# Two transformer layers on eight cores: halved first sections, a bias product on TensorE, probability copies on ScalarE, and the second MLP's first units inside the second attention

## The chip, the cores and the metric

The kernel runs on all 8 cores of one Trainium2 chip. Each core has its own engines: TensorE (PE in the rows; PEld is its weight load), VectorE (DVE), ScalarE (ACT), GpSimd (POOL) and SyncE (SP), which issues the DMAs. The metric is the device time in microseconds (us) of the slowest core. The batch of 16 sequences is split over the cores, two for each, and the cores exchange nothing.

## The reference

Two layers are applied to x (16 x 256 x 512, f32). Cut to what matters here:

```python
# layer 0: attention with 16 heads of 32, modulated by the condition, then an MLP
gamma1, gamma2, scale1, scale2, shift1, shift2 = split(silu(cond) @ Wada.T + bada)
h = layernorm(x) * (scale1 + 1) + shift1
q, k, v = h @ Wqkv.T + [q_bias, 0, v_bias]
qn, kn = q / |q| * sm, k / |k|
x = x + (softmax(qn @ kn.T + mask) @ v @ Wproj.T + bproj) * gamma1
x = x + (gelu((layernorm(x) * (scale2 + 1) + shift2) @ Wfc1.T + bfc1) @ Wfc2.T + bfc2) * gamma2
# layer 1: rotary attention with 8 query heads of 64 on one key and value head, then a gated MLP
h = x * rsqrt(mean(x**2) + eps) * ln1_w * (1 + cond @ ln1_tw.T)
q, k, v = rope(h @ Wq.T), rope(h @ Wk.T), h @ Wv.T
x = x + softmax(q @ k.T / 8) @ v @ Wo.T
h = x * rsqrt(mean(x**2) + eps) * ln2_w * (1 + cond @ ln2_tw.T)
x = x + (silu(h @ Wg.T) * (h @ Wu.T)) @ Wd.T
```

## The kernel before

A core holds 512 tokens: NB = 2 sequences b of 256, or TT = 4 tiles t of 128. Every big product is done as three f32r products (`split_products`, lines 155 to 157): each operand is split into a high part (a rounded copy, on ScalarE, line 130 for weights) and a low part (the difference, on VectorE, line 135). Weights stream in pieces of 1024 columns through a ring of 9 slots; a piece is loaded by SyncE when the piece 9 places before it has been used.

Each engine has its own program, written out by hand in order, and an instruction waits on semaphores. TensorE's results go to four shared banks `psF`, taken in turn in the order of the list `USES`, and to four banks `psS` (also called `psD`) that hold attention scores or the sums of an MLP's second product.

The stages, in order:

- Opening. The condition's sections (blocks of `Wada`: SCALE1, SHIFT1, GAMMA1 and so on, 1 MB each) are multiplied with silu(cond) two at a time: `section_rows` (line 781), a copy of the rows by VectorE (`take_rows`, line 1211), four transposes (`section_turn`, line 790) and a sum (`take_sections`). Pack 0 gives the scale and shift of the first normalisation. `modulate` (ScalarE), `second_pair` and `low_h` (VectorE) make the high and low parts hh and hl of the modulated h; q, k and v follow, and `keep_busy` (line 385) has TensorE multiply zeros while it waits.
- First attention: a loop of STEPS0 = 19 steps u, 50 to 126 us. In a step, VectorE takes the row maxima of two pairs of heads (`score_max0`, line 1296) and the reciprocals of the step before; ScalarE does the exponentials (line 604); GpSimd scales the probabilities (`even_two`, line 486); TensorE transposes them (`transposes_two`, line 855), and the result is copied out of its bank by `take_two`: the even unit on ScalarE (line 621), the odd one on VectorE (line 1323). Every second step ends in the product with v (`values0`, line 876). FILL0[u] lists what TensorE does besides in step u: the last q, k, v tiles, further sections ("rows", "turn", "gamma") and the output projection of tiles 0 and 1 ("out"). `A0_SPLITS` says in which step a weight piece is split.
- The projection's bias is added on GpSimd: `gamma_bias` (line 499) and `bias_tile` (line 506) in the steps BIASES0; `scale_output` (line 1341) and `add_scaled` (line 1345) on VectorE then add the projection times gamma1 to x.
- First MLP, 126 to 232 us: per chunk j of 128 hidden units, a product, gelu, split and a second product. Its first and last chunks go in units of one sequence b.
- Second attention: 11 steps, 240 to 282 us; FILL1 places the output projection tiles ("out1") 0 and 1 in steps 6 and 8, tiles 2 and 3 follow the loop. `transposes_h` (line 806), `modulate` (line 566) and `low_h` (line 1199) make h for the second MLP.
- Second MLP, 288 to 425 us: the hidden chunks 0 and 1 run in halves into `psS` (`gate_and_up_half`), then chunk after chunk, with the second product three chunks behind.

## Time and profile before

| | us |
|---|---|
| median of 3 runs | 429.43 (429.35 to 430.63) |
| the profiled execution | 430.43 |
| its span on the slowest core, from the first to the last instruction | 428.6 |
| TensorE busy in the span | 396.6 (93%) |
| VectorE, ScalarE, GpSimd busy | 250.2 (58%), 198.6 (46%), 98.1 (23%) |

The span of the profiled execution is 1.8 us shorter than its time: what lies around the instructions. Busy time of TensorE is modelled from its pipelined products, so that two products overlap in it. A row of an operation gives the engine, the line of the kernel, what was written and read, the shape, and in brackets how long the engine had been idle and what ended that.

### The profile page before, as it was taken

Reading aid. Unit: us, or ns where it says so; the run is one execution under the profiler, and the core shown is the slowest. Engines: PE = TensorE matmul, PEld = TensorE weight load, DVE = VectorE, ACT = ScalarE, POOL = GpSimd, SP = SyncE. Lnnn points to the kernel's source line nnn. Section 1 sums busy time; section 2 is a strip of 40 time slices with the busy share of each in tenths; the row PEclk is TensorE's granted clock in tenths of the full one; section 3 lists DMA queues with packets and bytes.
Section 4 is the critical chain, followed back from the end, with each engine's and each line's share of the span. In section 5 each row is a group of like instructions: output and inputs, shape, how many; then the busy total and the mean of one; then the engine's idle time right before and its main releaser. Section 6 shows DMA issues by size and latency. Waiting matters only on the chain.

```text
span 428.6 us, 6367 instructions; the slowest of 8 cores (425.5 to 428.6 us)
## 1 busy us (share of the span) xinstructions
PE 396.6 (93%) x2306; PEld 312.8 (73%) x2306; DVE 250.2 (58%) x590; ACT 198.6 (46%) x435; POOL 98.1 (23%) x90
## 2 busy tenths in 40 slices
PE   5599979999589999999999979889999999999997
PEld 4478755556369988888888756669888888888875
DVE  0589799998967376422578698554534424333322
ACT  2345476987735476633134588313524223423220
POOL 0111247786731700000012577310000000000000
PEclk9699999999779999999999999999999999999999
DMA  8994184640004113223205040002334143130002
GB/s 222 294 329 178 58 238 161 193 141 3 1 2 147 39 61 109 93 93 88 86 2 196 2 147 2 1 2 99 98 98 132 31 134 98 49 99 1 0 2 99
DMA packets 10703, 40.99 MB, mean 96 GB/s; under 512 B 1192, under 2 KB 1320, under 8 KB 9520
## 3 DMA queue, kind: packets, MB, share of 16 engines
q1 hardware_dynamic: 10672, 40.58, 29.7%
q8 instruction: 19, 0.31, 0.3%
q14 instruction: 12, 0.10, 0.1%
HBM read 39.52 MB, written 1.06 MB: 95 GB/s over the span
## 4 chain that ended last, share of the span: by engine, by line
PE 70%; DVE 7%; DMA 6%; POOL 6%; issue 5%; ACT 4%; SPq 0%; ACTq 0%; POOLq 0%; DVEq 0%
PE psF L155 14%; PE psF L157 14%; PE psF L156 14%; PE psS L155 8%; PE psS L157 8%; PE psS L156 8%; POOL prob_sb L486 5%; DMA x_sb<-x 3%; DMA ring_raw<-projT 2%; ACT prob_sb L613 2%; PE psF L806 2%; DMA gamma_sb<-gamma_rows 1%; PE psF L996 1%; DVE ring_low L135 1%; ACT ring_high L130 1%
## 5 line engine op out<-in xcount | busy, mean ns | idle before, releaser
L156 PE MATMUL psF<-hl_sb,ring_high 128*128 128x512 f32 (+1 forms) x200 | 73.5, 367 | 0.0
L157 PE MATMUL psF<-hh_sb,ring_low 128*128 128x512 f32 (+1 forms) x200 | 73.4, 367 | 0.0
L155 PE MATMUL psF<-hh_sb,ring_high 128*128 128x512 f32 (+1 forms) x200 | 73.4, 367 | 0.0
L135 DVE TENSOR_TENSOR ring_low<-ring_raw,ring_high 128x1024 fp32r<-128x1024 f32 (+1 forms) x53 | 66.8, 1270 | 7.1 <-ACT ring_high L130 7.0
L130 ACT ACTIVATE ring_high<-ring_raw 128x1024 fp32r<-128x1024 f32 (+1 forms) x53 | 54.6, 1043 | 18.4 <-DMA ring_raw<-qkvT 15.3
L155 PE MATMUL psS<-ring_high,uh 128*128 128x512 f32 x112 | 44.5, 398 | 0.2 <-DVE ring_low L135 0.2
L157 PE MATMUL psS<-ring_high,ul 128*128 128x512 f32 x112 | 44.3, 396 | 0.0
L156 PE MATMUL psS<-ring_low,uh 128*128 128x512 f32 x112 | 44.3, 396 | 0.0
L486 POOL TENSOR_TENSOR prob_sb<-prob_sb,rd_sb 128x512 f32<-128x512 f32 x32 | 38.3, 1215 | 26.2 <-DVE rd_sb L1310 26.2
L155 PE MATMUL psF<-ring_high,hh_sb 128*128 128x512 f32 (+1 forms) x104 | 40.5, 390 | 2.6 <-DVE hl_sb L1333 1.0
L1362 DVE TENSOR_TENSOR act<-psF,gate 128x512 f32<-128x512 f32 x14 | 9.7, 691 | 56.7 <-PE psF L157 56.7
L156 PEld LDWEIGHTS psF<-hl_sb,ring_high 128*128 128x128 f32 x200 | 37.5, 188 | 7.2
L155 PEld LDWEIGHTS psF<-hh_sb,ring_high 128*128 128x128 f32 x200 | 37.5, 188 | 7.1
L157 PEld LDWEIGHTS psF<-hh_sb,ring_low 128*128 128x128 f32 x200 | 37.5, 188 | 6.9
L474 POOL TENSOR_TENSOR rstd_sb<-var_sb,minus_half_sb 128x1 f32<-128x1 f32 x16 | 10.5, 655 | 132.7 <-DVE var_sb L1171 91.2
L157 PE MATMUL psF<-ring_high,hl_sb 128*128 128x512 f32 (+1 forms) x104 | 39.2, 377 | 0.0
L156 PE MATMUL psF<-ring_low,hh_sb 128*128 128x512 f32 (+1 forms) x104 | 39.1, 376 | 0.0
L604 ACT ACTIVATE prob_sb<-prob_sb,nmax_sb 128x256 f32<-128x256 f32 x64 | 31.7, 498 | 9.6 <-DVE nmax_sb L1296 9.6
L662 ACT ACTIVATE act<-psF,small_sb 128x256 f32<-128x256 f32 (+1 forms) x22 | 12.5, 569 | 42.2 <-PE psF L157 42.2
L675 ACT ACTIVATE uh<-act 128x512 fp32r<-128x512 f32 x16 | 10.1, 633 | 44.7 <-DVE act L1362 44.7
L155 PEld LDWEIGHTS psF<-ring_high,hh_sb 128*128 128x128 f32 x104 | 19.6, 189 | 8.4 <-DVE hl_sb L1333 1.4
L1357 DVE TENSOR_TENSOR ul<-act,uh 128x256 fp32r<-128x256 f32 (+1 forms) x18 | 9.4, 525 | 27.2 <-ACT uh L665 26.9
(158 smaller groups left out, 725.4 us busy)
## 6 DMA issues: line engine op xcount, KB each, us to landing
ring_section<-WadaT SPq DMA_DIRECT2D x6, 1024.0 KB, 15.6
ring_raw<-fc1T SPq DMA_DIRECT2D x8, 512.0 KB, 5.0
ring_raw<-fc2T SPq DMA_DIRECT2D x8, 512.0 KB, 5.0
ring_raw<-gateT SPq DMA_DIRECT2D x8, 512.0 KB, 4.4
ring_raw<-upT SPq DMA_DIRECT2D x8, 512.0 KB, 3.8
ring_raw<-downT SPq DMA_DIRECT2D x8, 512.0 KB, 3.9
ring_raw<-qkvT SPq DMA_DIRECT2D x6, 512.0 KB, 17.4
x_sb<-x SPq DMA_DIRECT2D x4, 256.0 KB, 14.4
```

Of the source, the lines that this page charges most:

```text
L130: act.activation(self.high[n % RING][:, 0:width], self.raw[n % RING][:, 0:width], ACT.Copy).then_inc(self.high_ready, 1)
L135: dve.tensor_tensor(self.low[n % RING][:, 0:width], self.raw[n % RING][:, 0:width], self.high[n % RING][:, 0:width].bitcast(F32), ALU.subt ...
L155: pe.matmul(out, stat[0], mov[0], start=first, stop=False)
L156: pe.matmul(out, stat[0], mov[1], start=False, stop=False)
L157: return pe.matmul(out, stat[1], mov[0], start=False, stop=last)
L474: pool.tensor_tensor(rstd[:, t:t + 1], var[:, t:t + 1], minus_half[:, 0:1], ALU.pow).then_inc(rstd_ready, 1)
L486: pool.tensor_tensor(p, p, rd[:, first:first + 2, qc:qc + 1].to_broadcast([P, 2, L]), ALU.mult).then_inc(a0.even_ready, 1)
L604: ins = act.activation(prob[:, slot, qc, :], prob[:, slot, qc, :], ACT.Exp, scale=-1.0, bias=nmax[:, slot, qc:qc + 1], accum_out=den[:, sl ...
L662: act.activation(act32[:, n % 2, own], unit_bank(n), ACT.Gelu_apprx_tanh, bias=b1[:, j:j + 1]).then_inc(m0.act_ready, 1)
L675: act.activation(m.parts[j % len(m.parts)][0], act32[:, j % 2, :], ACT.Copy).then_inc(m.uh_ready, 1)
L1357: dve.tensor_tensor(low[:, own], act32[:, n % 2, own], high[:, own].bitcast(F32), ALU.subtract).then_inc(m0.ul_ready, 1)
L1362: dve.tensor_tensor(act32[:, j % 2, :], hidden_bank("up", j), gate[:, j % 2, :], ALU.mult).then_inc(m1.act_ready, 1)
```

## The change

- The first two sections are loaded as halves: each half holds columns 0 to 255 (or 256 to 511) of both SCALE1 and SHIFT1, so that one half gives scale and shift of two of the four feature blocks. x tiles 0 and 1 are issued before them, and the third qkv piece before the q and v biases.
- The projection's bias becomes a product on TensorE of a matrix of ones with the bias's high and low rows. The six GpSimd operations for it go; GpSimd adds the scaled projection of tiles 0 and 1 to x in steps 12 and 15 (`add_residual`), which VectorE did.
- Nine odd units of `take_two` move from VectorE to ScalarE (COPIES_ON_ACT).
- FILL0 is set out anew: sections earlier, both turns in steps 8 and 11 instead of 16 and 18, the output tiles in steps 12 and 14 instead of 10 and 12; from step 2 on a step's scores come before its fills (FILLS_FIRST); the projection's weight pieces are split in steps 4 and 5 instead of 2 and 6.
- In the second attention the projection tile 1 moves from step 8 to 7, h of sequence 0 is made for tiles 0 and 1 in step 9, and the gate and up products of chunks 0 and 1 for sequence 0 are done in step 10, ahead of projection tiles 2 and 3. The second MLP then goes on in units (UNITS1): chunk 2 for sequence 0, the second products of chunks 0 and 1 for sequence 0 with the transposes of sequence 1 between, chunks 0 to 2 for sequence 1, and so on. One more piece (of down) is split in the attention.

```diff
-HALVES0, HALVES1 = 4, 2
+HALVES0, HALVES1, DOWNS1 = 4, 3, 2
-BIASES0 = (8, 9, 10, 12, 14, 16)
-FILL0 = [[("k", 3)], [], [("v", 2)], [("v", 3)], [("rows", 1)], [("gamma",)], [], [("rows", 2)], [], [("rows", 3)], [("out", 0)],
-         [], [("out", 1)], [], [], [], [("turn", 2)], [], [("turn", 3), ("h", MLP0, 0, 0), ("h", MLP0, 0, 1)]]
-RESIDUALS0 = {11: [("add", 0)], 13: [("stats", 0), ("add", 1)], 15: [("stats", 1)]}
-FILL1 = [[("qa", 3)], [], [], [], [], [], [("out1", 0)], [], [("out1", 1)], [], []]
+FILL0 = [[("k", 3)], [], [("v", 2), ("rows", 1)], [], [("v", 3)], [], [("rows", 2), ("gamma",)], [], [("turn", 2)], [("rows", 3)],
+         [], [("turn", 3)], [("out", 0)], [], [("out", 1)], [], [], [], [("h", MLP0, 0, 0), ("h", MLP0, 0, 1)]]
+RESIDUALS0 = {13: [("stats", 0)], 16: [("stats", 1)]}
+FILL1 = [[("qa", 3)], [], [], [], [], [], [("out1", 0)], [("out1", 1)], [],
+         [("h", MLP1, 0, 0), ("h", MLP1, 0, 1)], [(kind, 0, j) for j in range(2) for kind in ("gateb", "upb")]]
+UNITS1 = [(j, b) for b in range(NB) for j in range(HALVES1)] + [(j, None) for j in range(HALVES1, NJ)]
-FILLS_FIRST = 4
+FILLS_FIRST = 2
+COPIES_ON_ACT = (1, 3, 5, 7, 9, 13, 17, 21, 31,)
+def on_act(h):
+    return h % 2 == 0 or h in COPIES_ON_ACT
+ADDS0 = (12, 15)
...
-BUSY = {("rows", 0): 6, ("second", 0): 8, ("q", 0): 8, ("qa", 0): 6, ("o1", 7): 6}
+BUSY = {("half", 0): 18, ("q", 0): 8, ("qa", 0): 6}
...
-        A0_SPLITS = {2: proj_pieces[0], 6: proj_pieces[1]} | {(8, 13, 14, 15, 17)[i]: n for i, n in enumerate(fc1_first)}
-        A1_SPLITS = {1: gated_first[0], 2: gated_first[1], 3: gated_first[2], 4: gated_first[3]}
+        A0_SPLITS = {4: proj_pieces[0], 5: proj_pieces[1]} | {(12, 13, 14, 15, 17)[i]: n for i, n in enumerate(fc1_first)}
+        A1_SPLITS = {1: gated_first[0], 2: gated_first[1], 3: gated_first[2], 4: gated_first[3], 5: gated_first[4]}
...
             def _(sp):
+                load_x(0)
+                load_x(1)
                 stream.load(sp, 0)
-                load_x(0)
                 stream.load(sp, 1)
-                load_x(1)
-                for n in qkv_pieces[:2]:
+                for n in qkv_pieces[:3]:
...
             def _(pool):
+                def add_residual(t):
+                    pool.wait_ge(a0.out_taken, t + 1)
+                    pool.tensor_tensor(x[:, t, :], x[:, t, :], xn[:, t, :], ALU.add).then_inc(x1_ready, 1)
...
+                    if u in ADDS0:
+                        add_residual(ADDS0.index(u))
...
             def _(act):
+                modulate(ATTENTION0, 0, 0)
                 stream.split_high(act, qkv_pieces[0])
-                modulate(ATTENTION0, 0, 0)
...
+                act.activation(bias_parts[:, :], bias_raw, ACT.Copy).then_inc(bias_high, 1)
+                act.activation(ones[:, :], ident, ACT.Copy, scale=0.0, bias=1.0).then_inc(bias_high, 1)
...
                         take_two(2 * (u - 2))
+                        if on_act(2 * (u - 2) + 1):
+                            take_two(2 * (u - 2) + 1)
...
+                    if u == STEPS1 - 2:
+                        modulate(MLP1, 0, 0)
+                        modulate(MLP1, 0, 1)
+                        load_table(ACT.Silu)
...
             def _(pe):
                 def project_out(a, name, key, t):
+                    if a is a0:
+                        pe.wait_ge(bias_ready, 1)
+                        pe.matmul(ps[:, :], ones[:, :], bias_parts[:, :], start=True, stop=False)
...
+                def mlp1():
+                    for j in range(2, HALVES1):
+                        gate_and_up(j)
+                    pe.wait_ge(a1.exp_ready, NB * H1)
+                    for j in range(DOWNS1):
+                        if j == DOWNS1 - 1:
+                            for pair in range(2):
+                                transposes_h(MLP1, 1, pair)
+                        down(m1, "down", j, range(TB), j)
+                    for n in range(HALVES1, 2 * HALVES1):
+                        gate_and_up(n)
...
                 pe.wait_ge(silu_ready, 1)
+                half_rows(0)
+                transposes_h(ATTENTION0, 0, 0)
+                transposes_h(ATTENTION0, 0, 1)
+                half_turn(0)
+                half_rows(1)
+                half_turn(1)
...
             def _(dve):
-                take_rows(0)
-                take_sections(0)
+                take_half_rows(0)
+                take_half(0)
+                take_half_rows(1)
+                low_h(ATTENTION0, 0, 0)
+                take_half(1)
                 second_pair(ATTENTION0, 0)
                 stream.split_low(dve, qkv_pieces[0])
-                low_h(ATTENTION0, 0, 0)
                 low_h(ATTENTION0, 0, 1)
...
+                low = slice(D0, 2 * D0)
+                dve.tensor_tensor(bias_parts[low, :], bias_raw[low, :], bias_parts[low, :].bitcast(F32), ALU.subtract).then_inc(bias_ready, 1)
...
-                    if 2 <= u < PAIRS + 2:
+                    if 2 <= u < PAIRS + 2 and not on_act(2 * (u - 2) + 1):
                         take_two(2 * (u - 2) + 1)
...
+                gated_product(0)
+                low_unit1(0)
+                add_output(a1.proj_ready, 3, bank("out1", 2)[:, :], 2, x3_ready)
+                statistics(MLP1, 2, x3_ready, 3)
+                gated_product(1)
+                low_unit1(1)
+                normalise(MLP1, 2)
                 add_output(a1.proj_ready, TT, bank("out1", 3)[:, :], 3, x3_ready)
```

Here `half_rows`, `half_turn`, `take_half_rows` and `take_half` do for a half section what `section_rows`, `section_turn`, `take_rows` and `take_sections` do for a pack, in banks of `psS`; `gate_and_up(n)` is the gate and the up product of unit n.

## Rows read from the trace of the kernel before

**Rows 1.** Busy time of each engine by stretch, TensorE's granted clock, DMA.
```profile
core 3: us, PE busy (x) PEld busy (x) DVE busy (x) ACT busy (x) POOL busy (x), PEclk, DMA share, GB/s
0.00:22.04 22.04, 12.44 (x73) 10.07 (x73) 7.00 (x19) 7.14 (x10) 1.81 (x8) 0.85 0.91 260
22.04:50.20 28.16, 28.15 (x137) 22.39 (x138) 22.83 (x46) 12.50 (x18) 5.11 (x4) 1.00 0.56 186
50.20:74.80 24.60, 20.65 (x182) 14.12 (x182) 23.91 (x95) 17.37 (x57) 12.49 (x11) 1.00 0.63 196
74.80:98.80 24.00, 22.31 (x234) 14.11 (x236) 22.07 (x86) 20.05 (x66) 18.97 (x17) 1.00 0.48 151
98.80:114.80 16.00, 10.88 (x112) 7.68 (x104) 14.88 (x60) 13.46 (x42) 11.05 (x9) 0.94 0.01 3
114.80:126.55 11.75, 9.86 (x65) 6.97 (x65) 8.00 (x20) 3.94 (x7) 6.68 (x7) 0.65 0.00 1
126.55:232.60 106.05, 106.05 (x554) 89.54 (x552) 57.74 (x114) 49.91 (x84) 12.60 (x13) 1.00 0.28 92
262.20:281.87 19.67, 17.50 (x116) 12.43 (x117) 11.41 (x30) 8.32 (x26) 8.10 (x9) 1.00 0.00 1
281.87:301.56 19.69, 19.06 (x136) 17.45 (x137) 9.97 (x26) 6.43 (x13) 1.10 (x2) 1.00 0.17 56
301.56:425.50 123.94, 123.64 (x530) 98.79 (x528) 46.83 (x54) 36.78 (x49) 0.00 (x0) 1.00 0.22 70
```

**Rows 2.** The opening in order of time: start, duration, instruction, idle before it.
```profile
9.77 0.69 DVE L1160 BATCH_NORM_STATS2 stats_sb<-x_sb 128x6 f32<-128x512 f32 x1 [9.77 <-DMA x_sb<-x]
12.83 1.06 PE L781 MATMUL psF<-ring_section,silu_sb 128*32 128x512 f32 x8 [1.93 <-DMA ring_section<-WadaT]
16.10 0.68 DVE L1211 COPY rows_sb<-psF 128x512 f32<-128x512 f32 x1
16.94 1.06 ACT L130 ACTIVATE ring_high<-ring_raw 128x1024 fp32r<-128x1024 f32 x1 [11.54 <-DMA ring_raw<-qkvT]
20.07 1.22 DVE L135 TENSOR_TENSOR ring_low<-ring_raw,ring_high 128x1024 fp32r<-128x1024 f32 x1
22.04 0.47 PE L155 MATMUL psF<-ring_high,hh_sb 128*128 128x512 f32 x1 [0.32 <-DVE hl_sb L1205]
23.68 0.19 PEld L155 LDWEIGHTS psF<-ring_high,hh_sb 128*128 128x128 f32 x1 [0.45 <-DVE ring_low L135]
```

**Rows 3.** Groups of the first attention: count, busy us, mean ns, idle before.
```profile
L1323 DVE COPY pT_sb<-psF 128x512 f32<-128x512 f32 x16 | 10.9, 684 | 1.4 <-PE psF L855 1.2
L1345 DVE TENSOR_TENSOR x_sb<-x_sb,xn_sb 128x512 f32<-128x512 f32 x2 | 1.4, 680 | 0.0
L621 ACT ACTIVATE pT_sb<-psF 128x512 f32<-128x512 f32 x16 | 9.3, 582 | 3.2 <-PE psF L855 3.2
L506 POOL TENSOR_TENSOR x_sb<-x_sb,xn_sb 128x512 f32<-128x512 f32 x4 | 5.1, 1275 | 0.0
L499 POOL TENSOR_TENSOR xn_sb<-gamma_sb,out_bias_sb 128x512 f32<-128x512 f32 x2 | 2.6, 1308 | 1.8 <-issue 1.8
```

**Rows 4.** Instructions of the first attention in order of time.
```profile
87.38 1.30 POOL L499 TENSOR_TENSOR xn_sb<-gamma_sb,out_bias_sb 128x512 f32<-128x512 f32 x1 [1.77 <-issue]
87.44 2.33 DVE L135 TENSOR_TENSOR ring_low<-ring_raw,ring_high 128x1024 fp32r<-128x1024 f32 x1
118.67 1.06 PE L790 MATMUL psF<-small_sb,rows_sb 128*128 128x128 f32 x4
124.10 1.12 PE L790 MATMUL psF<-small_sb,rows_sb 128*128 128x128 f32 x4
```

**Rows 5.** The way from the second attention to the second MLP, in order of time.
```profile
278.37 1.50 PE L385 MATMUL psF<-silu_sb 128*128 128x128 f32 x12
281.87 0.47 PE L155 MATMUL psF<-ring_high,hh_sb 128*128 128x512 f32 x1 [0.99 <-DVE hl_sb L1333]
285.38 1.57 ACT L566 ACTIVATE hh_sb<-psF,mod_sb 128x256 fp32r<-128x256 f32 x4 [4.07 <-PE psF L806]
286.94 1.65 DVE L1199 SCALAR_TENSOR_TENSOR hl_sb<-psF,mod_sb,hh_sb 128x256 fp32r<-128x256 f32 x4
```

More of the change, by code:

```diff
@@ L755, in _, with half_rows, half_turn @@
                         stream.split_high(act, A1_SPLITS[u])
-                for b in range(NB):
-                    for pair in range(2):
-                        modulate(MLP1, b, pair)
-                load_table(ACT.Silu)
-                for j in range(NJ):
-                    silu_gate(j)
-                    high_u(m1, j)
-                    for n in SPLIT1[j]:
-                        stream.split_high(act, n)
+                    if u == STEPS1 - 2:
+                        modulate(MLP1, 0, 0)
+                        modulate(MLP1, 0, 1)
+                        load_table(ACT.Silu)
+                for n, (j, b) in enumerate(UNITS1):
+                    if n == HALVES1:
+                        modulate(MLP1, 1, 0)
+                        modulate(MLP1, 1, 1)
+                    silu_gate(n)
+                    if n == UNIT1_END[j] - 1:
+                        for piece in SPLIT1[j]:
+                            stream.split_high(act, piece)
             @block.tensor
             def _(pe):
+                def half_rows(i):
+                    ps = bank("half", i)
+                    wait(pe, rows_taken, i)
+                    keep_busy(pe, psF[0][:, 0:P], BUSY.get(("half", i), 0))
+                    n = stream.piece("section", i)
+                    pe.wait_ge(*stream.arrival(n))
+                    w = stream.section[n % RING][:, :].rearrange("p (k n) -> p k n", k=CC)
+                    for k in range(CC):
+                        last = pe.matmul(ps[32 * k:32 * (k + 1), :], silu[:, k, NB:NB + 32], w[:, k, :], start=True, stop=True)
+                    last.then_inc(rows_ready, 1)
+                def half_turn(i):
+                    ps = bank("half_turn", i)
+                    wait(pe, summed, i)
+                    pe.wait_ge(rows_taken, i + 1)
+                    for c in range(CC):
+                        last = pe.transpose(ps[:, c * P:(c + 1) * P], rows[:, i, c * P:(c + 1) * P], ident[:, :])
+                    last.then_inc(turned, 1)
                 def section_rows(pack):
@@ L930, in down, with hidden_unit @@
                     return last
[L932 to L941 removed]
+                def hidden_unit(kind, n):
+                    j, b = UNITS1[n]
+                    ready = m1.gated if kind == "gate" else m1.up_ready
+                    if b is None:
+                        return hidden(kind, kind, j, MLP1, ready)
+                    next_bank(pe, kind + "b", b, j)
+                    stream.wait_for(pe, kind, j * C)
+                    for k in range(CC):
+                        pe.wait_ge(hl_ready, 4 * MLP1 + 2 * b + k // 2 + 1)
+                        last = split_products(pe, unit1_bank(kind, n), stream.parts(kind, j * C + k * P, P),
+                                              (hh[:, k, columns(b)], hl[:, k, columns(b)]), k == 0, k == CC - 1)
+                    last.then_inc(ready, 1)
```

255 lines of the change are left out of this document (128 added, 127 removed).

## The prediction

> **What bounds the kernel now.** I first looked at the span and clock of each core, which agree, and so follow the slowest core of the profiled execution: 430.43 us. Next comes the table of busy time by stretch [rows 1], where the reader is to compare TensorE's busy time with the length of each stretch. From 22.04 to 50.20, from 126.55 to 232.60 and from 301.56 to 425.50 they are equal within 0.3 us: TensorE is the bound, and the change takes no product away there. Time can be won in three places only.
>
> - The opening, 22.04 us until the first qkv product. The DMAs are busy 91% of it [rows 1]. The chain of waits runs through the arrival of the qkv weights at 16.94 (ScalarE had waited 11.54 us for them), their high part, their low part at 20.07 and the low part of h [rows 2].
> - The first attention, 50.20 to 126.55. The three stretches up to 114.80 hold 64.60 us, in which VectorE is busy 23.91 + 22.07 + 14.88 = 60.86, or 94%, TensorE 53.84, ScalarE 50.88 and GpSimd 42.51 [rows 1]. VectorE sets the pace here. In the tail that follows, 11.75 us, no engine but TensorE is near full, and its granted clock is 0.65 [rows 1].
> - The way into the second MLP, 262.20 to 301.56. TensorE is idle for 19.67 - 17.50 = 2.17 and 19.69 - 19.06 = 0.63 us, and 1.50 us of its busy time there are zeros [rows 1, 5]. So 4.3 us are the most that can be won.
>
> **The opening.** The weights' place in the DMA queue is the same to the byte (the same 2 MB of sections and x tiles go before them), so 16.94 stays. After it come the high part 1.06, the low part 1.22 and a short start of some 0.2: the first product can't come before 19.4, which is 2.6 us earlier than now. At present the low part starts at 20.07, since VectorE does pack 0's rows and sums first; the half sections let rows and products (0.68 and 1.06 for a whole section [rows 2]) run beside each other. But `take_half(1)` and `second_pair` still stand ahead of the split in VectorE's order, and what waits behind them is the second half of the weights, which TensorE awaits at 23.68 already now. The split can start at 18.0 (16.94 + 1.06) at best. I take the middle between that and 20.07, so 1.1 us are won. The worst is one split later, -1.2. TensorE has no gap to 50.20, so what is won here is kept.
>
> **The first attention.** VectorE loses eight copies of 0.684 before the tail, 5.5 us (the ninth, unit 31, falls in the tail), and two adds of 0.680, 1.4 us [rows 3]. It gains the low part of the bias, some 0.68 by the nearest row, the adds. It then stands at 60.9 - 6.2 = 54.7. ScalarE gains eight copies of 0.582, 4.7 us [rows 3], and the high part and the ones, at most 0.58 each and together some 0.9: 56.4. So ScalarE becomes the busiest. TensorE comes to 53.8 + 2.2 (the two turns, which enter this part) + 0.5 (half of the bias products) = 56.5, the same. If the busiest engine is again busy 94% of the time, the part lasts 56.4 / 0.942 = 59.9 instead of 64.6: **4.7 us**. It is at best 8.2 (no idle time at all), and nothing if the in-order queues give it back (rival A).
>
> The tail loses the two turns, 1.06 + 1.12 [rows 4]: **2.2 us**. TensorE stalls in the stretch before and its clock falls to a mean of 0.65 [rows 1]. With full clock the other 7.68 us of work would take 0.35 x 7.68 = 2.7 less, which I keep for the range. All of this part's VectorE and ScalarE work for the turns goes forward with them; it is small beside the copies.
>
> The new wait is on GpSimd. In step 12 `add_residual(0)` waits until VectorE has scaled the projection of tile 0, which TensorE does in the same step. The scaled probabilities of the next two units (`even_two`) are queued behind it, and for these TensorE's transposes wait. Such a wait for another engine's work in this queue costs 1.77 us in the trace, the one for gamma, which now ends before it matters [rows 4]; the split that may stand on VectorE ahead of the scale takes up to 2.33 [rows 4]. So it lies between 0 and 2.3. GpSimd loses four adds of 1.275 and two products of 1.308, 7.7 us [rows 3], and gains two adds, 2.6, so it has slack to catch up with; I take **-1.0**.
>
> The weight splits that move to steps 4 and 5 (two of 1.2 each) are on VectorE as before, and the projection's weights are there by then or the ScalarE copy behind them waits: VectorE's new slack of 5 us covers it, and without it a split costs its 1.2.
>
> **Bias products.** Each of the four is one product of 512 columns. In the last stretch 530 products take 123.64 us, so 0.23 each [rows 1]. Four are 0.9; two lie beside TensorE's idle time in the attention, two in the run of output tiles that TensorE bounds: **-0.5** (0 to -0.9).
>
> **The second attention.** The units in its last steps are 2 chunks x 2 (gate and up) x 12 products of half width, 5.6 us at 0.23 per whole one. They can take the place of the 2.8 us of idle time and the 1.5 us of zeros [rows 1, 5]. What comes instead: the heads of tiles 0 and 1 are needed in step 9 already, h of sequence 0 needs `modulate` (1.57 for four blocks) and its low part (1.65) before the first unit, and VectorE's part of the last heads, for which TensorE waits 0.99 now [rows 5], stays. I take 0.99 once and half of the 1.57 (the two pairs of blocks overlap), 1.8 us: **2.5 us won** of 4.3. The best is 4.3. At worst the whole chain is exposed: 0.99 + 1.57 + 1.65 and eight transposes, some 1.4 (twice the 1.06 of a turn [rows 4] at the clock ratio 0.65): 5.6, or -1.3. The additional split in step 5 (ScalarE 1.06, VectorE 1.22 [rows 2]) lies beside the projection tile 0 of step 6; without that cover it costs 1.2. `gated_product(1)` now waits on VectorE behind the add of tile 2, and ScalarE's next unit for it; TensorE has tiles 2 and 3 to do meanwhile (two times 12 products, 5.6 us), which hides it. SyncE's loads go out when a slot's piece has been used, and pieces of gate and up are used earlier; DMA has a share of 0.17 there [rows 1], so nothing is late. From then on TensorE bounds, and the products are the same in number.
>
> **Sum.** 1.1 + 4.7 + 2.2 - 1.0 - 0.5 + 2.5 = 9.0. From the profiled execution's 430.43 that gives 421.4. It is 1.0 above the median of the runs, 429.43, so the forecast is **420.4 us** (2.1% faster).
>
> **Rivals.**
>
> A. The loop's order sets its pace, not a busy sum. For it: ScalarE and TensorE would both come to 56 us, ScalarE now waits 3.2 us for transposes in its even copies alone [rows 3], and exponentials that the next step needs are queued behind the added copies. Against it: VectorE, the engine at 94%, is the one relieved. The 4.7 falls away: a gain of 4.3, **425.1 us**.
>
> B. Slower: TensorE's clock falls at the second MLP. The change drops the 1.50 us of zeros that bridged the idle time in front of tile 2 [rows 5]. If the chain of h is exposed there, TensorE idles some 5 us just before its bound work. The trace shows what follows such idling: from 98.80 to 114.80 it is idle for 5.1 of 16.0 us, and in the next stretch the granted clock is 0.65, a part of it at the lower level of 1.2 GHz; with 1.7 idle of 24.00 it stays at 1.00 [rows 1]. Priced: the chain's -1.3 instead of +2.5, and the 11.2 us of units and tiles 2 and 3 at 0.65 (6.0 more) or at half speed (11.2 more): 430.2 to 435.4, middle **432.8 us**. It decides once the chain is exposed and some 5 us of that work run at the lower level, since then the gain of 9.0 is used up. Against it: step 10's attention work and the transposes keep TensorE busy between.
> The Trainium skill, "TensorE: Matmul & The Clock Gate", Part 1, has half clock as the default state, which activity releases and idling brings back. The rows at 0.65 after idling agree, and by that rule B needs no more than the idle time.
>
> C. The changes in attention only move waits: the loop's 4.7 is missing, and the units aren't hidden (-1.3), but the clock stays. 1.1 + 2.2 - 1.0 - 0.5 - 1.3 = 0.5: **428.9 us**, which is no difference that measurement of this kernel can tell (0.3%, 1.3 us).
>
> D. More: GpSimd's instructions slow VectorE's, and four fewer of them help beyond their own time. The split at 87.44 that runs beside GpSimd's product at 87.38 takes 2.33, where another takes 1.22 [rows 2, 4]. Four net fewer at 1.11 are 4.4 us: **416.0 us**. Against it: ScalarE and TensorE would be the bound, whom this doesn't speed up.
> The Trainium skill, "SBUF — State Buffer", section "Who interferes with whom", says that a VectorE instruction with two inputs in SBUF and a GpSimd instruction that reads SBUF exclude each other; the one pair of rows agrees. By it the two adds that come in could each hold a split back as well, 2.2 us, for the six that go.
>
> **How the numbers follow.** The forecast 0.54; A 0.20, since an in-order loop with three engines near 56 us has little play; B 0.10, as it needs two things at once; C 0.08; D 0.08. Faster by over 0.3%: 0.54 + 0.20 + 0.08 = 0.82; within: C, 0.08; slower: B, 0.10. The range takes in the forecast with the loop's best (3.5 more) and the tail at full clock (2.7 more), 414.2, and at the other end A with the second attention's gain gone too (425.1 + 2.5), 427.6. C and B lie outside, 0.18.
>
> **What would show it.** In the changed kernel's profile: the first qkv product between 19.4 and 22, forecast 20.9; VectorE's copies of transposes seven instead of sixteen, and ScalarE the busiest but TensorE in the loop; the first product of the first MLP's stretch (126.55 now) near 119.5; no turns behind step 11 and a clock above 0.65 in the tail; GpSimd's first add of tile 0 with a wait under 2.3; the first gate products ahead of projection tile 2, with under 2 us idle around them and granted clock 1.00. It is wrong if VectorE's freed time turns into waits for ScalarE's copies (A), if the clock falls at the units (B), or if the MLPs' TensorE-bound stretches grow.

## The result, and the profile of the changed kernel

The changed kernel takes **442.08 us** (441.56 to 442.38 in four of five timed runs, 464.53 in the fifth) against 429.43: 1.0276 times the time before, 95% interval 1.0248 to 1.0303. The forecast was 420.4, with a range up to 427.6. The span of each core, and its mean granted clock, in the profiled execution:

```profile
core 0: 424.3 us, clock 0.988
core 1: 422.6 us, clock 0.987
core 2: 439.8 us, clock 0.922
core 3: 439.5 us, clock 0.922
core 4: 438.4 us, clock 0.929
core 5: 437.6 us, clock 0.930
core 6: 422.4 us, clock 0.992
core 7: 419.8 us, clock 0.994
```

Four cores need 420 to 424 us, less than any core before (425.5 to 428.6), and four need 438 to 440, at a lower mean clock. The two cores of a pair (0 and 1, 2 and 3, and so on) go together in every execution on record. The number can't be understood without this: in all six executions of the changed kernel two or all four of the pairs are caught in this way, and the ratios below compare executions without a caught pair wherever a kernel has any. The time is that of the slowest core. In the execution of 464.53 us all four pairs are caught, one of them at a mean clock of 0.83, which a fall at the second MLP alone, 0.92 here, doesn't give: its fall began earlier. The change therefore has two results, which are told apart below: the clock, and the work.

**The clock.** Busy time by stretch on core 2 (columns: stretch, length, busy time of TensorE, its weight loads, VectorE, ScalarE, GpSimd with the number of instructions, granted clock, DMA share, GB/s):

```profile
280.00:282.00 2.00, 2.00 (x20) 2.00 (x19) 0.47 (x2) 0.44 (x2) 0.00 (x0) 1.00 0.00 0
282.00:284.00 2.00, 2.00 (x19) 2.00 (x18) 0.43 (x1) 0.57 (x2) 0.00 (x0) 1.00 0.00 0
284.00:286.00 2.00, 2.00 (x10) 1.65 (x9) 0.00 (x0) 0.00 (x0) 0.00 (x0) 0.86 0.00 0
286.00:288.00 2.00, 2.00 (x10) 1.65 (x9) 0.82 (x2) 0.00 (x0) 0.00 (x0) 0.81 0.00 0
...
310.00:410.00 100.00, 100.00 (x382) 83.28 (x382) 36.08 (x40) 28.93 (x39) 0.00 (x0) 0.81 0.24 69
```

The clock falls between 284 and 286 us, in the middle of uninterrupted TensorE work, and stays at 0.81 to the end of the kernel. Core 0, which isn't caught, has in the same work:

```profile
278.90:285.30 6.40, 6.39 (x51) 6.27 (x52) 1.92 (x5) 2.65 (x6) 0.00 (x0) 1.00 0.01 3
...
310.00:410.00 100.00, 100.00 (x431) 80.40 (x430) 36.43 (x42) 29.97 (x40) 0.00 (x0) 1.00 0.23 68
```

In 100 us of the last stage core 0 issues 431 products, core 2 only 382: one every 0.232 and every 0.262 us, 1.13 times as far apart. The same in single products, two on core 2 and two on core 0 (start, duration, instruction):

```profile
349.98 0.43 PE L155 MATMUL psS<-ring_low,uh 128*128 128x512 f32 x1
350.25 0.43 PE L156 MATMUL psS<-ring_high,ul 128*128 128x512 f32 x1
```

```profile
342.28 0.40 PE L155 MATMUL psS<-ring_low,uh 128*128 128x512 f32 x1
342.52 0.40 PE L156 MATMUL psS<-ring_high,ul 128*128 128x512 f32 x1
```

TensorE has no gap on either core; each product is simply slower. The price is 439.8 - 424.3 = 15.5 us between cores 2 and 0 (16.3 from the first unit on, which core 2 starts 0.8 us earlier).

**The work.** For the rest of the change the starts of the same instruction, averaged over the eight cores, tell more than one core does (the last line over the cores that aren't caught):

| start of | before | after | gained so far |
|---|---|---|---|
| the first qkv product | 21.7 | 19.4 | 2.3 |
| the first row maximum of the first attention | 49.9 | 48.3 | 1.6 |
| the last row maximum | 112.1 | 108.8 | 3.3 |
| the first product of the first MLP | 130.9 | 127.9 | 3.0 |
| the queries of the second attention | 222.3 | 219.3 | 3.0 |
| end of the span | 427.3 | 422.3 | 5.0 |

The opening on core 0, which answers to [rows 2]:

```profile
10.60 1.07 PE L810 MATMUL psS<-ring_section,silu_sb 128*32 128x512 f32 x8
...
13.69 1.07 PE L810 MATMUL psS<-ring_section,silu_sb 128*32 128x512 f32 x8 [0.55 <-DMA ring_section<-firstT]
...
16.89 1.00 DVE L1246 TENSOR_SCALAR h_sb<-psS,mod_sb 128x256 f32<-128x256 f32 x2
17.13 1.06 ACT L129 ACTIVATE ring_high<-ring_raw 128x1024 fp32r<-128x1024 f32 x1 [1.71 <-DMA ring_raw<-qkvT]
...
18.22 1.23 DVE L134 TENSOR_TENSOR ring_low<-ring_raw,ring_high 128x1024 fp32r<-128x1024 f32 x1 [0.34 <-ACT ring_high L129]
...
19.50 0.50 PE L154 MATMUL psF<-ring_high,hh_sb 128*128 128x512 f32 x1 [1.43 <-DVE ring_low L134]
```

VectorE is free by the time the weights' high part is there (18.22, idle for 0.34 us), so the chain runs through the weights alone: 17.13 + 1.06 + 1.23 comes to 19.42, and the product starts at 19.50.

The first attention on core 0: its loop and its tail, then the groups that answer to [rows 3].

```profile
49.00:109.60 60.60, 54.47 (x520) 36.81 (x519) 53.01 (x226) 51.59 (x161) 35.95 (x31) 0.97 0.46 140
109.60:122.61 13.01, 8.58 (x69) 5.81 (x67) 9.12 (x20) 7.42 (x19) 8.38 (x8) 0.83 0.01 1
```

```profile
L647 ACT ACTIVATE pT_sb<-psF 128x512 f32<-128x512 f32 x25 | 13.9, 589 | 3.7 <-PE psF L907 3.7
...
L1397 DVE COPY pT_sb<-psF 128x512 f32<-128x512 f32 x7 | 4.8, 681 | 0.4 <-PE psF L907 0.4
...
L536 POOL TENSOR_TENSOR x_sb<-x_sb,xn_sb 128x512 f32<-128x512 f32 x2 | 4.4, 2216 | 4.3 <-DVE xn_sb L1416 4.3
```

The copies moved as written, 25 on ScalarE and 7 on VectorE. But VectorE is now busy 87% of the loop (53.01 of 60.60), ScalarE 85% and TensorE 90%: nobody is at the 94% that VectorE had before. With the same end as the three stretches of [rows 1], 2.82 us behind the last row maximum, it is

```profile
49.04:112.45 63.41, 56.17 (x531) 38.09 (x529) 55.47 (x232) 54.44 (x170) 38.20 (x33) 0.97 0.44 134
```

And GpSimd's two additions take 2.2 us each, behind a wait of 4.3. Here they are, with what stands behind them in GpSimd's queue and what VectorE does meanwhile:

```profile
101.75 2.18 POOL L536 TENSOR_TENSOR x_sb<-x_sb,xn_sb 128x512 f32<-128x512 f32 x1 [4.31 <-DVE xn_sb L1416]
103.89 2.03 POOL L512 TENSOR_TENSOR prob_sb<-prob_sb,rd_sb 128x512 f32<-128x512 f32 x2
...
113.21 2.25 POOL L536 TENSOR_TENSOR x_sb<-x_sb,xn_sb 128x512 f32<-128x512 f32 x1
...
115.43 2.03 POOL L512 TENSOR_TENSOR prob_sb<-prob_sb,rd_sb 128x512 f32<-128x512 f32 x2
```

```profile
101.58 1.22 DVE L134 TENSOR_TENSOR ring_low<-ring_raw,ring_high 128x1024 fp32r<-128x1024 f32 x1
...
113.08 1.25 DVE L134 TENSOR_TENSOR ring_low<-ring_raw,ring_high 128x1024 fp32r<-128x1024 f32 x1
```

Each addition starts just after a split on VectorE and takes almost 1 us more than the mean of 1.275 of such an addition in [rows 3]. The one at 113.21 stands ahead of the last two units of probabilities, from which the tail's chain of waits runs on through transposes and values.

How long the tail is goes with the granted clock. From the last row maximum to the first product of the first MLP, on cores 0 and 7 of the same execution:

```profile
109.63:129.84 20.21, 15.78 (x95) 11.58 (x93) 13.79 (x30) 10.69 (x23) 8.56 (x9) 0.83 0.00 1
107.50:125.27 17.77, 13.34 (x95) 9.80 (x93) 13.10 (x27) 10.69 (x23) 8.35 (x7) 1.00 0.00 1
```

Core 7 alone keeps 1.00; the others fall to the lower level (1.2 GHz, 0.50) for a part of the tail and need 18.8 to 20.2 us. Before, all eight fell, and needed 18.6, core 3 20.2.

The way to the second MLP on core 2, which answers to [rows 5]:

```profile
272.98 1.08 PE L1063 MATMUL psF<-pT_sb,gamma_sb 128*64 128x256 f32 x8 [0.87 <-DVE pT_sb L1402]
...
275.56 1.06 PE L858 MATMUL psF<-small_sb,xn_sb 128*128 128x128 f32 x8 [0.48 <-DVE xn_sb L1236]
...
276.23 1.57 ACT L592 ACTIVATE hh_sb<-psF,mod_sb 128x256 fp32r<-128x256 f32 x4 [0.94 <-PE psF L858]
...
277.10 1.66 DVE L1257 SCALAR_TENSOR_TENSOR hl_sb<-psF,mod_sb,hh_sb 128x256 fp32r<-128x256 f32 x4 [0.75 <-ACT hh_sb L592]
...
278.12 0.36 PE L154 MATMUL psF<-hh_sb,ring_high 128*128 128x256 f32 x1 [0.48 <-DVE hl_sb L1257]
```

TensorE waits there 0.87 + 0.48 + 0.48 = 1.83 us: the chain of h is mostly hidden, and the units begin 6.4 us before the clock falls (5.6 to 6.6 on the four caught cores).

### The profile page after: what moved, and what is told of

Read it like the earlier page. It is cut to its first block, busy times and chain, and to the rows that moved or that the text cites. A ratio compares the mean times of both kernels' runs of the same rounds, so it can differ in the third digit from the quotient of the medians.

```text
span 439.8 us, 6434 instructions; the slowest of 8 cores (419.8 to 439.8 us)
## 1 busy us (share of the span) xinstructions
PE 413.3 (94%) x2334; PEld 331.4 (75%) x2334; DVE 246.4 (56%) x590; ACT 204.3 (46%) x452; POOL 94.4 (21%) x86
## 3 DMA queue, kind: packets, MB, share of 16 engines
HBM read 39.52 MB, written 1.06 MB: 92 GB/s over the span
## 4 chain that ended last, share of the span: by engine, by line
PE 72%; ACT 7%; DVE 5%; POOL 3%; issue 3%; DVEq 0%; ACTq 0%
PE psF L154 14%; PE psF L155 14%; PE psF L156 14%; PE psS L154 7%; PE psS L156 7%; PE psS L155 7%; ACT prob_sb L639 2%; POOL prob_sb L512 2%; ACT prob_sb L630 1%; PE psF L833 1%; PE psF L907 1%; PE psF L858 1%; PE psF L928 1%; POOL x_sb L536 1%; DVE prob_sb L1370 1%
## 5 line engine op out<-in xcount | busy, mean ns | idle before, releaser
L154 PE MATMUL psF<-hh_sb,ring_high 128*128 128x512 f32 (+1 forms) x240 | 88.6, 369 | 0.5 <-DVE hl_sb L1257 0.5
L155 PE MATMUL psF<-hl_sb,ring_high 128*128 128x512 f32 (+1 forms) x240 | 88.5, 369 | 0.0
L156 PE MATMUL psF<-hh_sb,ring_low 128*128 128x512 f32 (+1 forms) x240 | 88.5, 369 | 0.0
L129 ACT ACTIVATE ring_high<-ring_raw 128x1024 fp32r<-128x1024 f32 (+1 forms) x53 | 54.7, 1045 | 7.2 <-DMA ring_raw<-qkvT 7.2
L154 PEld LDWEIGHTS psF<-hh_sb,ring_high 128*128 128x128 f32 x240 | 49.3, 205 | 7.8 <-issue 1.2
L155 PEld LDWEIGHTS psF<-hl_sb,ring_high 128*128 128x128 f32 x240 | 49.3, 206 | 6.6
L156 PEld LDWEIGHTS psF<-hh_sb,ring_low 128*128 128x128 f32 x240 | 49.3, 205 | 6.3
L1439 DVE TENSOR_TENSOR act<-psF,gate 128x512 f32<-128x512 f32 (+1 forms) x19 | 11.5, 607 | 73.3 <-PE psF L156 46.1
L700 ACT ACTIVATE uh<-act 128x512 fp32r<-128x512 f32 (+1 forms) x19 | 10.7, 564 | 58.8 <-DVE act L1439 58.8
L697 ACT ACTIVATE gate<-psF 128x512 f32<-128x512 f32 (+1 forms) x19 | 10.1, 531 | 46.8 <-PE psF L156 46.8
L156 PEld LDWEIGHTS psS<-ring_high,ul 128*128 128x128 f32 x112 | 23.0, 206 | 5.0
## 6 DMA issues: line engine op xcount, KB each, us to landing
ring_raw<-qkvT SPq DMA_DIRECT2D x6, 512.0 KB, 16.3
```

What stands on the lines that cost most here:

```text
L129: act.activation(self.high[n % RING][:, 0:width], self.raw[n % RING][:, 0:width], ACT.Copy).then_inc(self.high_ready, 1)
L154: pe.matmul(out, stat[0], mov[0], start=first, stop=False)
L155: pe.matmul(out, stat[0], mov[1], start=False, stop=False)
L156: return pe.matmul(out, stat[1], mov[0], start=False, stop=last)
L697: act.activation(gate[:, n % 2, own], unit1_bank("gate", n), ACT.Silu).then_inc(m1.gate_ready, 1)
L700: act.activation(m1.parts[UNITS1[n][0] % len(m1.parts)][0][:, own], act32[:, n % 2, own], ACT.Copy).then_inc(m1.uh_ready, 1)
```

## Experiments: what brings the clock down

Theory S puts it to the second MLP's units straight behind the attention, theory H to the shorter first half.

**The first half alone** (HALVES1, FILL1, the way to the second MLP with its twelve zero products, and the MLP itself as before):

```diff
-HALVES0, HALVES1, DOWNS1 = 4, 3, 2
+HALVES0, HALVES1 = 4, 2
-FILL1 = [..., [("out1", 0)], [("out1", 1)], [], [("h", MLP1, 0, 0), ("h", MLP1, 0, 1)], [(kind, 0, j) ...]]
+FILL1 = [..., [("out1", 0)], [], [("out1", 1)], [], []]
-BUSY = {("half", 0): 18, ("q", 0): 8, ("qa", 0): 6}
+BUSY = {("half", 0): 18, ("q", 0): 8, ("qa", 0): 6, ("o1", 7): 6}
...
+                mlp(m1, "down", gate_and_up, HALVES1)
```

> The changed kernel with the second attention and the second MLP as they were before: opening, bias product, copies and fills of the first attention stay changed. Theory S (the gate and up units that follow straight on the second attention's last step make the granted clock fall to 0.81 on pairs of cores): clock 0.98 or more on all cores, and the time of the slowest core falls by what the first half gains, about 3 us of 429.4, to 426.5. Theory H (the shorter first half, with less rest for TensorE, brings the fall): some cores at 0.81 in the last stage and about 440 us.

427.36 us, 0.9946 of the kernel before (0.9926 to 0.9965), and no core at 0.81 in any of four executions. Theory H, by which the shorter first half is enough, falls; whether the units or the missing zeros matter, this run can't tell.

**The second half alone** on the kernel before (the same lines the other way round):

> The kernel before with the second attention's fills and the second MLP's units alone. Theory S: pairs of cores at 0.81 from about 285 us to the end, slowest core 440 to 445 us, undisturbed cores 2 us shorter than before (about 425). Theory H: all clocks at 0.98 or more and about 427.4 us.

443.43 us, with three or four pairs caught in three of four executions; the fourth took 428.32. In the profiled one all eight cores are caught:

```profile
core 0: 441.3 us, clock 0.922
...
core 7: 440.4 us, clock 0.923
```

So the second half's part, with its zeros left out, brings the fall by itself. In the one execution without a fall it is worth about 1 us.

**Zeros restored** in the changed kernel:

```diff
-BUSY = {("half", 0): 18, ("q", 0): 8, ("qa", 0): 6}
+BUSY = {("half", 0): 18, ("q", 0): 8, ("qa", 0): 6, ("o1", 7): 6}
```

> The changed kernel with the twelve zero products in front of the last head's product restored. Theory I (idle time of TensorE before the units sets off the fall of the clock): no 0.81, about 425.5 us. Theory S: no difference from the changed kernel, 442 us with some pairs of cores at 0.81.

426.79 us, 0.9921 (0.9899 to 0.9942), with pairs caught in two of five executions instead of all. One line takes away most of the 15 us: what stands ahead of the units matters, and theory S as it was put (no difference) is too narrow.

**Projection tiles 2 and 3 ahead of the units:**

```diff
-         [("h", MLP1, 0, 0), ("h", MLP1, 0, 1)], [(kind, 0, j) for j in range(2) for kind in ("gateb", "upb")]]
+         [("h", MLP1, 0, 0), ("h", MLP1, 0, 1)], []]
...
-                    for j in range(2, HALVES1):
+                    for j in range(HALVES1):
                         gate_and_up(j)
```

> The changed kernel with projection tiles 2 and 3 ahead of the first units of the second MLP instead of behind them. Theory S: the fall to 0.81 comes with half-width products straight behind the attention, so with 512-column products in between it is gone: about 426 us. Rival (any dense work from the attention on to the end brings it): 0.81 on some pairs as in the changed kernel, about 442 us.

429.05 us, 0.9982 (0.9970 to 0.9994); some pair was caught in four of ten executions. The fall is rarer, and the gain is gone too: tile 2 now waits for the last heads, and TensorE, with no zeros to do, idles. On core 7:

```profile
278.00:282.00 4.00, 1.50 (x6) 1.12 (x4) 1.76 (x5) 2.13 (x5) 0.00 (x0) 0.80 0.00 0
280.50:283.50 3.00, 2.78 (x7) 2.23 (x8) 0.12 (x1) 0.00 (x0) 0.00 (x0) 0.50 0.00 0
280.72 0.77 PE L154 MATMUL psF<-ring_high,hh_sb 128*128 128x512 f32 x1 [2.50 <-issue]
```

The 0.80 of the first stretch isn't the level of 0.81 but a mean of two: after 2.50 us without work the clock falls to the lower level (0.50 in the second stretch) for the start of tile 2, and from 283.80 on it is 1.00 again. All eight cores of this profiled execution show that. It is the fall that rival B described, and another one than the changed kernel's.

**Zeros spread over the idle places:**

```diff
+BUSY = {..., ("o1", 6): 3, ("h", MLP1, 0, 0): 2, ("o1", 7): 2, ("gateb", 0, 0): 2}
```

> The changed kernel with zero products spread over TensorE's idle places before the first units: six before the last but one head's product (0.87 us idle there in the changed kernel), four before the transposes of h (0.48), four before the last head's product and four before the first unit (0.48). Theory S with the step from light to full TensorE work as its trigger: no cores at 0.81 that begin it near 284 us, 426 us or less. Rival (the half-width units alone bring it, whatever comes before): two or more pairs of cores at 0.81 in most executions, 442 us.

426.70 us, 0.9924 (0.9909 to 0.9939); one pair in one of six executions.

**Only chunk 0's units in step 10:**

```diff
-[(kind, 0, j) for j in range(2) for kind in ("gateb", "upb")]
+[(kind, 0, j) for j in range(1) for kind in ("gateb", "upb")]
```

> The changed kernel with only chunk 0's two units (2.8 us of half-width products) in step 10, and chunk 1's behind projection tile 3. Theory S with the length of the half-width run as its trigger: 0.81 becomes rare and the time is about 426 us. Rival (the step from light to full work counts, whatever its length): pairs at 0.81 as in the changed kernel, 442 us.

441.75 us; pairs caught in five of six executions, the sixth took 426.46. Half as many units bring the fall about as often.

After the experiments on the attention (below) two more were made on the best of the whole change. **More than twice the zeros** (42 instead of 18):

```diff
-("o1", 6): 3, ("h", MLP1, 0, 0): 2, ("o1", 7): 2, ("gateb", 0, 0): 2}
+("o1", 6): 6, ("h", MLP1, 0, 0): 5, ("o1", 7): 5, ("gateb", 0, 0): 5}
```

> The whole change with both additions on VectorE and twice as many zero products in the places before the first units (42 instead of 18). If it is the light stretch of TensorE work ahead of the units that lets the clock fall, more zeros make the fall rarer than in the run with 18: no more than one pair of cores in all executions, at a price of some 2 us (425.5). If zeros have no bearing on it, one pair in most executions as there, and 440 us.

426.33 us, 0.9928 (0.9912 to 0.9944), no core caught in six executions; the run with 18 on the same base (`zeros_adds` below) had a pair in four of six. The price is 2.3 to 2.8 us against that run's two executions without a fall, 424.02 and 423.52.

**Tile 2 between attention and units:**

```diff
-[("h", MLP1, 0, 0), ("h", MLP1, 0, 1)], [(kind, 0, j) ...]]
+[("h", MLP1, 0, 0), ("h", MLP1, 0, 1)], [("out1", 2)] + [(kind, 0, j) ...]]
```

> The whole change with both additions on VectorE, the spread zeros, and projection tile 2 between the last head's product and the first units. If half-width products straight behind the attention set the fall off, 2.8 us of 512-column products in between make it rare: 424 to 426 us on all cores. If any full TensorE work there does, it stays as frequent as in the run without: one pair in most executions, 440 us.

427.40 us, 0.9947 (0.9929 to 0.9965); pairs caught in two of six executions. It neither removes the fall nor keeps the gain. In the profiled execution, which has no core at 0.81, seven of the eight cores fall to the lower level for the start of tile 2, as in the run with both tiles ahead (on core 0 after a wait of 2.06 us):

```profile
278.40:281.40 3.00, 3.00 (x8) 2.34 (x7) 0.00 (x0) 0.00 (x0) 0.00 (x0) 0.50 0.00 0
```

Together: without zeros ahead of the units, 14 of 16 executions were caught (the changed kernel, one unit, the second half alone); with 12 or 18 of them, in two of five, one of six, four of six and, with tile 2 between, two of six; with 42, in none of six. That zeros ahead of the units make the fall rarer is shown. That they do so by filling the light stretch of TensorE work there is argued: no run put the same zeros elsewhere, and the same 18 gave one of six and four of six, on two different chips. Nor is the fall itself new with the change. The kernel before, run beside these experiments, was caught in 11 of 68 executions, and a first half with the turns late (below) in 4 of 12, some of them, with a pair at a mean of 0.81 to 0.88, much earlier than the second MLP; the change makes regular what was occasional. By that measure none of four and none of six say that the fall is rare, not that it is gone. What sets it off stays open; no run shifted the cores' dense work against each other, for one.

## Experiments: where the first half's gain went

Unless another base is named, these stand on the first half alone (0.9946), where no core was caught. A difference of two such ratios is good to some 0.25%, 1 us, an estimate from their intervals.

**All odd copies back on VectorE:** `COPIES_ON_ACT = ()`.

> The first half's changes alone, with all odd copies of the probabilities back on VectorE. The forecast's theory (VectorE's load sets the first attention's pace): about 4.7 us slower than the first half's changes alone, 427.4, so 432. Theory A (the loop's order sets the pace): the same within 0.7 us.

1.0002 of the kernel before (0.9992 to 1.0011): the copies are worth 0.56%, 2.4 us. Neither expectation holds: where VectorE's copies stand matters, at half the size forecast. In the profiled executions the loop is 63.6 us instead of 60.2 (mean of the cores), and the tail 0.7 shorter.

**The opening as before** (whole sections, `section_rows`, `section_turn`, x tiles behind the first section):

```diff
-                half_rows(0)
-                transposes_h(ATTENTION0, 0, 0)
...
+USES = ([("rows", 0), ("h", 0, 0, 0), ("turn", 0), ("h", 0, 0, 1)] + ...
```

> The first half's changes without the halved sections: opening as before, the rest of the first half changed. By the comparison of the starts (first qkv product 2.3 us earlier, first MLP 3.0 us earlier), the opening is most of the first half's gain: 429.4 to 429.7, against 427.4 with it. By the forecast's sizes (opening 1.1, attention 5 or more): 428.5.

1.0004 (0.9987 to 1.0020): the halved sections are worth 0.58%, 2.5 us. Opening and copies together are 4.9 us, more than the 2.3 that the first half gains: if the two add up, the rest of it costs some 2.6.

**Additions back on VectorE:**

```diff
-RESIDUALS0 = {13: [("stats", 0)], 16: [("stats", 1)]}
-ADDS0 = (12, 15)
+RESIDUALS0 = {13: [("add", 0), ("stats", 0)], 16: [("add", 1), ("stats", 1)]}
+ADDS0 = ()
```

> The first half's changes alone, with the two additions of the scaled projection back on VectorE. Theory G (GpSimd's queue sets the tail of the first attention: its addition in step 15, 2.25 us from 113.21 in the changed kernel, stands ahead of the last two scaled units): some 1.5 us faster than the first half's changes alone, 0.991 of the kernel before instead of 0.995. Forecast's theory (VectorE is the engine to relieve): 1.4 us of VectorE's work come back, so the same or slower, 0.995 to 0.998.

425.19 us, **0.9899** (0.9885 to 0.9912), no core caught in four executions: 0.47%, 2.0 us under the first half alone. GpSimd's last units now run without a break, and the addition costs VectorE 0.94 us where nobody waits:

```profile
110.33 6.00 POOL L503 TENSOR_TENSOR prob_sb<-prob_sb,rd_sb 128x512 f32<-128x512 f32 x4 [0.59 <-DVE rd_sb L1376]
```

```profile
115.94 0.94 DVE L1412 TENSOR_TENSOR x_sb<-x_sb,xn_sb 128x512 f32<-128x512 f32 x1
```

From the last row maximum to the first MLP's first product it is 17.2 us on every core, against 18.6 in the first half alone, 19.1 in the changed kernel and 18.8 before (means of the cores). More than half of that is the clock. Core 0 here, and cores 0 and 3 of the first half alone:

```profile
109.73:126.93 17.20, 13.36 (x95) 9.79 (x94) 13.97 (x28) 10.70 (x23) 7.74 (x7) 1.00 0.00 1
```

```profile
108.48:128.68 20.20, 15.78 (x95) 11.53 (x94) 13.70 (x30) 10.68 (x23) 8.42 (x8) 0.83 0.00 1
108.66:126.42 17.76, 13.35 (x94) 9.82 (x93) 13.07 (x27) 10.69 (x23) 8.36 (x8) 1.00 0.00 1
```

With the clock at 1.00 the additions on GpSimd cost 17.76 - 17.20 = 0.6 us; the fall costs up to 2.4 on top. It comes on four of the eight cores of the first half alone, on seven in the changed kernel and on none here, nor in the profiled execution of the last run of this section. That the wait for GpSimd brings it is likely, but rests on these few executions.

**Turns back in steps 15 and 18:**

```diff
-[("turn", 2)], [("rows", 3)], [], [("turn", 3)], [("out", 0)], [], [("out", 1)], [], [], [], [("h", MLP0, 0, 0), ...
+[], [("rows", 3)], [], [], [("out", 0)], [], [("out", 1)], [("turn", 2)], [], [], [("turn", 3), ("h", MLP0, 0, 0), ...
```

> The first half's changes alone, with the turns back in steps 15 and 18 instead of 8 and 11. The forecast's term (the tail is 2.2 us shorter without the turns): 2.2 us slower than the first half's changes alone, 1.000 of the kernel before. Theory G (the tail waits for GpSimd, and TensorE's turns lie beside that): within 0.7 us of it, 0.995.

0.9974 (0.9960 to 0.9987): 0.28%, 1.2 us, between the two and just beyond what such a difference is good for: half of the forecast's 2.2, with GpSimd's addition still in the way. A pair was caught in four of twelve executions, though the second MLP is that of the kernel before.

**Eight copies on ScalarE, nothing else,** on the kernel before: `COPIES_ON_ACT = (1, 3, 5, 7, 9, 13, 17, 21)` and the counts of the copies.

> The kernel before with eight of the nine odd copies on ScalarE (all but the last) and nothing else. If the copies are worth by themselves what taking them back cost (2.4 us): 0.994 of the kernel before. If they pay only with the new fills and the relieved GpSimd (theory A): within 0.3% of the kernel before.

1.0017 (1.0007 to 1.0026), no gain at all. VectorE is relieved there by eight copies just the same:

```profile
49.50:112.50 63.00, 54.71 (x518) 36.46 (x517) 54.98 (x223) 51.79 (x161) 39.79 (x35) 0.97 0.42 135
```

It is busy 54.98 of 63.00 us, 87%, and the loop is as long as ever (62.4 us against 62.2, means of the cores). So VectorE's 94% wasn't what set the pace; the copies pay only with the rest of the first half.

**The whole change with the spread zeros and the additions on VectorE:**

> The whole change with the zero products spread before the first units (as in that run) and the two additions back on VectorE. Theory G: 1.5 us under the run with the spread zeros alone (0.9924 of the kernel before), so 0.989, about 425 us. Forecast's theory: 0.992 or more.

Without a fall it is the fastest of all, 423.52 and 424.02 (0.9865, 0.9848 to 0.9883), but a pair was caught in four of six executions, so its median is 438.67. Where every execution counts, the first half alone with the additions on VectorE, 425.19 in four executions, beats both kernels; with the clock kept by enough zeros the second half's part adds nothing to it (426.33).

## Why the prediction was wrong, point by point

- **The clock, rival B.** This is the step that decides: the sum has no term for the clock, and "granted clock 1.00" stands among its signs. "The rivals" gave the fall a chance of 0.10, a place (in front of the units), a cause (the dropped 1.50 us of zeros) and 430.2 to 435.4 us. Place and cause were near: zeros restored take most of it away. What failed is the kind of fall, and with it chance and price. It was thought to follow an idle stretch of some 5 us, to go to the lower level of 1.2 GHz and to last over 11.2 us of work. The trace shows 1.83 us of waits, a fall to 0.81 that begins some 6 us into uninterrupted work and lasts to the end, 155 us, on pairs of cores: 15.5 us. The argument "step 10's attention work and the transposes keep TensorE busy between" spoke of the wrong condition. The sign "under 2 us idle around them" came true, and the clock fell all the same. No row of the kernel before shows that level, as its profiled execution wasn't caught. The fall that B did describe, to the lower level after an idle stretch, is seen in the two runs that put tile 2 ahead of the units.
The Trainium skill, "TensorE: Matmul & The Clock Gate", Part 1, has a third state beside half and full clock: a limit on the peak current takes a whole die to 13/16 of the clock once three of its four cores run dense products, and holds it there while the load lasts. The level (13/16 is 0.81) and its lasting agree with the rows. Two things differ, and there the measurement decides: one pair of a die fell while the other kept 1.00, and in the kernel before, on all eight cores, the first MLP's products ran at 1.00 (106.05 us without a gap on core 3 [rows 1]).
- **The opening, 1.1.** 2.3 by the starts of the first product and 2.5 by undoing it: mis-sized, inside its bounds (-1.2 to 2.6). The step that failed is "I take the middle between that and 20.07" (which is 1.0, not 1.1): VectorE's half sections are done before the weights' high part, so the split starts at 18.2, next to the bound of 18.0. Some 0.7 of it is lost again before the first row maximum, as TensorE is not quite without gaps there (core 0 waits 0.71 us at 32.02 for the normalised x).
- **The first attention's loop, 4.7.** From the first to the last row maximum 62.2 us became 60.5: 1.7. The steps that failed are "VectorE sets the pace here" and "If the busiest engine is again busy 94% of the time". The busy sums came out near (VectorE 55.47, ScalarE 54.44, TensorE 56.17 us on core 0, for 54.7, 56.4 and 56.5), but the busiest fills 89% of the 63.41 us. Relieved alone, VectorE leaves the time as it was; a busy share of 94% over 64 us was an average in which each engine waits in turn for the others' order. That is rival A's mechanism, in part: A had the loop gain nothing, and it gained 1.7. A's total of 4.3 us is also what the slowest core that isn't caught shows (428.6 - 424.3), by luck, as the opening, the loop and the tail all differ from A's terms.
- **The tail, 2.2.** From the last row maximum to the first MLP it is 0.3 us longer instead of 2.2 shorter. The turns are gone, and undoing that costs 1.2, not 2.2. But GpSimd's second addition stands in the chain that sets the end, and the clock, whose 2.7 us the prediction left to the range, decides more than either: 17.8 us where it stays at 1.00, 18.8 to 20.2 where it falls. With the additions back on VectorE it stays on every core, and the tail is 1.6 shorter than before. The 0.65 that the prediction read was core 3's, the core with the longest tail before (20.2 us, 18.6 on the others).
- **The new wait, -1.0 (0 to 2.3).** The place was right (`add_residual` ahead of `even_two`), the size not: GpSimd waits 4.31 us for the scale, and both additions take 2.2 instead of 1.275. The bound of 1.77 came from a row that names no engine waited for ("issue"). "GpSimd loses ..., so it has slack" counted busy time, where the queue's order counts. Taking both additions out gives back 2.0 us, the clock's part in the tail included.
The Trainium skill, "SBUF — State Buffer", section "Who interferes with whom", has a VectorE instruction with two inputs in SBUF and a GpSimd instruction that reads SBUF exclude each other; the two additions, begun 0.17 and 0.13 us after a split and 0.9 to 1.0 us longer than the mean of [rows 3], agree. In the prediction it was the splits that were to be held (rival D); it was GpSimd.
- **The bias products, -0.5.** No run undoes them. In the run of output tiles one takes the 0.23 us that was counted: it starts at 126.80 on core 0, at a clock of 1.00, and the next product at 127.04.
- **The second attention, 2.5.** From the queries to the end the four cores that aren't caught need 203.2 us where the kernel before needs 205.0: 1.8 won, and TensorE's waits of 1.83 us are the 1.8 that was taken. By the slowest core the part alone gives about 1 us, in one execution. The mechanism was right and the size near, and both are worth nothing as long as the clock falls.

Without the fall the gain would have been 4 to 5 us instead of 9.0: loop and tail of the first attention were put too large, the new wait and the opening too small.

## What to carry to other kernels

A change that puts denser TensorE work behind a light stretch can lose far more by the clock than it saves in waits, on some cores only: look at the span and clock of every core, over the whole kernel and by stage, before explaining any stage, and try zero products ahead of the dense work before giving the change up. A high busy share doesn't make an engine the pace-setter in a loop of in-order queues; relieve that engine alone once, and see. An operation moved to an engine with slack must be placed by what is queued behind it.

## What the runs showed of the hardware that was not expected

- A granted clock of 0.81 that is neither of the two levels, sets in on both cores of a pair, 5.3 to 6.9 us after the units begin (18 caught cores in the profiled executions of three kernels), and holds to the end of the kernel. Products then follow each other after 0.262 us instead of 0.232: bound work takes 1.13 times as long, where 1 / 0.81 would be 1.23.
- Zero products ahead of the units, which compute nothing, make it rarer: 14 of 16 executions without them, 9 of 23 with 12 or 18, none of six with 42.
- In the same stage of the same execution the cores have different clocks: in the first attention's tail 1.00 and 17.8 us on one core, 0.83 and 20.2 us on another.
- An addition on GpSimd takes 2.2 us instead of 1.275 when a split on VectorE began just ahead of it.
